# Perceiver block: probabilities scaled on GpSimd, constants in pieces, router searches in parts, and the second cross-attention's entry reordered

## The chip, the cores and the metric

One core of a Trainium2 chip runs the whole kernel in one launch. The metric is the device time of that launch in microseconds, as the median of several runs. Its engines are TensorE (PE; its weight loads are PEld), VectorE (DVE), ScalarE (ACT), GpSimd (POOL) and SyncE (SP), which here only issues transfers. Each works through its own list of instructions in order, and semaphores order them against each other.

## The reference, cut to what matters

A batch of 32 latents of 32 tokens and 256 channels attends to a context of 257 keys per batch. All is float32.

```python
# layer 0
q, k, v = heads(x @ Wq + bq), heads(ctx @ Wk + bk), heads(ctx @ Wv + bv)    # 16 heads of 16
attn = softmax(q @ k.T / sqrt(16) + mask * -1e9)
x = x + (attn @ v) @ Wo + bo              # x normed before the queries
x = x + fft_real(compressed_attention(layernorm(x)))
x = x + experts(layernorm(x))             # router: 8 logits, softmax, top 2, then gates
# layer 1
q, k = rope(rms_norm(heads(x @ Wq.T))), rope(rms_norm(heads(ctx @ Wk.T)))
x = x + softmax(q @ k.T / 4) @ v @ Wo.T
x = x + causal_attention(layernorm(x))    # no weights
x = x + experts(layernorm(x))             # top 2 of 8 logits, softmax over the two
```

## The kernel before, in words

The kernel writes out each engine's list by hand. The 1024 tokens are NT = 8 tiles of 128 rows; a tile holds QB = 4 batches of the data. The time runs: start and first cross-attention (to 211 us), compressed attention with its transforms (to about 303), the first router and experts (to 503), the preparation of the second cross-attention (to 555), its slots (to 758), the causal attention (to about 808), the second router and experts.

**Slots.** `cross(l)` is written four times, once for each engine, and the same function `slots` walks them through (n, j): tile n, batch j. In one slot each engine does its part for several batches, some ahead by a constant (`KEYS_AHEAD`, `DIFF_AHEAD`, 1 for scores and values), some behind (`WEIGH_AHEAD` = -3, `MERGE_AHEAD` = -4). In the first cross-attention TensorE's slot is: scores of the next batch (L738), in slot 0 of a tile the output projection of tile n - 2 (L807), in the last two batches `turn_late` (L759), keys (L675), `weigh` of the batch three back (L788), and values (L716). After each weighing, four small matmuls multiply the reciprocals of the row sums with the identity (L792), which lays them out beside the products in bank 5. ScalarE then copies them to `parts_of` (L1366, function `shared`), and VectorE multiplies the products by them out of the bank (L1748, `merge`).

**Probabilities.** VectorE adds the mask and takes the maxima in two halves (`maxima`, L1701 and L1705); ScalarE computes the exponentials with their sums (`exps`, L1343) into `prob[j % 2]`; VectorE turns them in blocks of 32 in two halves (`flip`, L1726) and then takes the reciprocals (`shares`, L1717). SP stores the turned block to a buffer in memory (`bounce`, L539) once both flips are done, and one slot later loads it back regrouped in four transfers (L546) to `probT`, from where TensorE weighs. The last LATE = 2 batches skip this way: TensorE transposes them (L759), ScalarE and VectorE copy them (L1353, L1736). GpSimd subtracts each batch's last key from the context (`differ`, L2306) and spreads the queries to the two heads of a pair (`spread`, L2312); nothing else of its list hangs on the slots.

**Start.** SP issues both halves of x, the constants up to C_PLACE (1804 columns), the bias vectors, the three weights of the first cross-attention, and the first contexts. TensorE waits for all constants and all three weights before it turns the first normed tiles (L628) and projects the queries (L831).

**Router.** `experts` on TensorE computes the logits of eight tiles into bank 7 (L1115). VectorE waits for all, copies them (L2076), takes the maxima (L2079) and the indices (L2082) tile by tile, copies those (L2084), and goes on to ranks, slots and the tile's experts, which the weight loads, the scatter and the first expert tile wait for.

**Entry of the second cross-attention.** TensorE projects the queries (L855), ScalarE copies them and squares them; VectorE sums the squares (L1857), refines the inverse roots (L1797 to L1799) and rotates the queries (L1861 to L1869); TensorE turns them (L865), ScalarE copies them to `qT` (L1433), GpSimd spreads them. Meanwhile the keys ahead of the first slot go their own way: square (L1286), sum (L1792), norm (L1825), rotation on GpSimd (L2270 to L2274), turned on TensorE (L690), copied by ScalarE (L1296). `slots(..., -1)` begins with slot -1, whose scores are those of batch 0.

## Time and profile before

| | us |
|---|---|
| median of 3 runs | 986.67 (983.42 to 991.39) |
| the profiled execution | 988.23 |
| its span, first to last instruction | 986.4 |
| busy: TensorE / VectorE / ScalarE / GpSimd | 860.6 / 566.6 / 416.1 / 337.0 |
| mean granted clock of TensorE | 0.946 of full |

A stage is read by what its chain waits for. Busy shares of the whole span say little here: TensorE is above 95% in the first cross-attention and near half around the routers.

### The profile page before, as it was taken

The page shows a single profiled execution, that of the slowest core. Times are in us where ns is not written, and L with a number is a line of the kernel's source. Part 1 is how long each engine was busy: PE and PEld are TensorE (multiplying, and loading weights), DVE is VectorE, ACT ScalarE, POOL GpSimd, SP SyncE. Part 2 cuts the span into 40 slices and gives each one's busy share as a digit, 9 for nine tenths or more (in the row PEclk, how much of TensorE's full clock was granted, in tenths as well). Part 3 has the DMA queues.
Part 4 walks back from the last instruction along what each step waited for, and adds up shares of the span by engine and source line. Part 5 has one row for each costly group of instructions (what it writes and reads, how often), then busy time and mean ns, then how long its engine had stood idle before and what let it go on. Part 6 is the DMA issues. An engine that isn't in the chain of part 4 may idle for free.

```text
span 986.4 us, 23669 instructions
## 1 busy us (share of the span) xinstructions
PE 860.6 (87%) x8334; PEld 699.3 (71%) x8334; DVE 566.6 (57%) x1768; ACT 416.1 (42%) x1215; POOL 337.0 (34%) x388
## 2 busy tenths in 40 slices
PE   4999999979795899999996769999978766999992
PEld 2667767755574899999984557666656655999992
DVE  3677877760587611111147698888887767433334
ACT  2666666643232123233235457776665631010100
POOL 0322232001110511111142778988882523311111
PEclk9999999999897999999998789999999966999997
DMA  9488888691000999989551056677564004899984
GB/s 259 138 257 238 243 224 229 200 266 56 1 1 3 343 386 342 336 313 337 221 189 42 23 172 207 200 207 203 170 200 124 3 1 149 326 355 340 318 299 144
DMA packets 99253, 198.77 MB, mean 202 GB/s; under 512 B 21784, under 2 KB 72224, under 8 KB 90336
## 3 DMA queue, kind: packets, MB, share of 16 engines
q1 hardware_dynamic: 92256, 175.83, 55.0%
q10 hardware_dynamic: 3168, 11.58, 4.1%
q0 software_dynamic: 3744, 10.26, 2.7%
q8 instruction: 49, 0.80, 0.3%
q14 instruction: 36, 0.29, 0.1%
HBM read 148.80 MB, written 48.84 MB: 200 GB/s over the span
## 4 chain that ended last, share of the span: by engine, by line
PE 63%; DVE 16%; ACT 7%; issue 6%; DMA 5%; POOL 2%; SPq 1%; DVEq 1%; POOLq 0%; ACTq 0%
PE lower L1156 17%; PE upper L1166 12%; PE upper L716 7%; PE upper L675 6%; ACT arena L1343 3%; PE upper L1129 3%; PE upper L909 2%; DMA arena<-bounce 2%; PE lower L738 2%; PE upper L788 2%; DVE arena L1707 1%; DVE turned_probs L1726 1%; PE upper L831 1%; DVE x L2222 1%; DVE arena L2058 1%
## 5 line engine op out<-in xcount | busy, mean ns | idle before, releaser
L1156 PEld LDWEIGHTS lower<-arena 128*128 128x128 f32 x1472 | 171.2, 192 | 7.0 <-issue 2.7
L1156 PE MATMUL lower<-arena 128*128 128x128 f32 x1472 | 172.2, 275 | 3.9 <-issue 2.3
L2411 POOL DMA_INDIRECT ytok<-arena,dest x46 | 44.1, 959 | 244.6 <-DVE arena L2170 227.9
L716 PE MATMUL upper<-wkv,arena 128*128 128x256 f32 x512 | 126.8, 391 | 0.0
L1166 PE MATMUL upper<-arena 128*128 128x256 f32 x552 | 126.4, 379 | 0.0
L1166 PEld LDWEIGHTS upper<-arena 128*128 128x128 f32 x552 | 101.5, 190 | 11.9
L716 PEld LDWEIGHTS upper<-wkv,arena 128*128 128x128 f32 x512 | 92.7, 190 | 21.4 <-issue 10.9
L1588 ACT ACTIVATE arena<-lower,arena 128x128 f32<-128x128 f32 x184 | 52.5, 368 | 128.4 <-PE lower L1156 128.4
L2306 POOL TENSOR_TENSOR arena<-arena 128x512 f32<-128x512 f32 x64 | 68.0, 1076 | 70.9 <-DMA arena<-in_ctxT_dram 67.8
L1726 DVE STREAM_TRANSPOSE turned_probs<-arena 128x512 f32<-128x512 f32 x120 | 81.0, 694 | 0.6 <-ACT arena L1343 0.6
L1343 ACT ACTIVATE arena<-lower,arena 128x257 f32<-128x257 f32 x128 | 59.0, 475 | 29.3 <-DVE arena L1707 29.2
L675 PE MATMUL upper<-wkv,arena 128*128 128x256 f32 x256 | 66.7, 411 | 4.2 <-ACT arena L1270 4.2
L1594 ACT ACTIVATE arena<-lower 128x512 f32<-128x512 f32 x23 | 13.7, 597 | 127.7 <-PE lower L1156 127.7
L675 PE MATMUL upper<-arena,wkv 128*128 128x257 f32 x256 | 63.4, 391 | 0.8 <-ACT qT L1399 0.8
L1343 ACT ACTIVATE arena<-arena 128x257 f32<-128x257 f32 x128 | 63.2, 498 | 0.0
L675 PEld LDWEIGHTS upper<-wkv,arena 128*128 128x128 f32 x256 | 51.3, 210 | 11.9 <-issue 5.0
L675 PEld LDWEIGHTS upper<-arena,wkv 128*128 128x128 f32 x256 | 46.5, 190 | 16.7 <-issue 9.7
L2170 DVE COPY arena<-upper 128x256 f32<-128x256 f32 x46 | 19.5, 425 | 67.5 <-PE upper L1166 67.5
L2405 POOL DMA_INDIRECT xslot<-arena,slot x32 | 31.2, 976 | 72.4 <-DVE tile_expert L2139 36.0
L2158 DVE COPY arena<-lower 128x256 f32<-128x256 f32 x40 | 16.8, 420 | 66.4 <-PE lower L1140 66.4
L738 PE MATMUL lower<-arena 32*64 32x257 f32 x1024 | 45.0, 407 | 11.2 <-ACT arena L1343 8.3
L1701 DVE CUSTOM_DVE_ANT_0 arena<-lower,negmask 128x257 f32<-128x257 f32 x128 | 49.2, 422 | 8.8 <-issue 8.6
(276 smaller groups left out, 1533.6 us busy)
## 6 DMA issues: line engine op xcount, KB each, us to landing
arena<-in_ew_dram SPq DMA_DIRECT2D x69, 1024.0 KB, 6.9
bounce<-turned_probs SPq DMA_DIRECT2D x60, 512.0 KB, 3.0
arena<-bounce SPq DMA_DIRECT2D x240, 128.0 KB, 3.7
arena<-in_ew_dram SPq DMA_DIRECT2D x23, 512.0 KB, 9.3
arena<-in_ctxT_dram ACTq DMA_DIRECT2D x22, 514.0 KB, 6.1
xslot<-zero SPq DMA_DIRECT2D x2, 2967.0 KB, 18.2
arena<-xslot SPq DMA_DIRECT2D x46, 129.0 KB, 4.5
arena<-in_ctxT_dram SPq DMA_DIRECT2D x10, 514.0 KB, 6.0
```

The source lines that it names most:

```text
L675: ins = mm(o, a, v, start=(c == 0), stop=(c == KC - 1))
L716: ins = mm(bank[4][:, w * D:w * D + D], dctx[k2][:, c, j2, w * P:w * P + P], wkv[l][:, c, D:2 * D], start=(c == 0), stop=(c == KC - 1))
L738: ins = mm(bank[i][64 * c:64 * c + 64, 0:S], xq[k2][rows, c, j2, :, :].rearrange("p e q -> p (e q)"), ktb[j2 % 2][rows, c, :], start=True, ...
L1156: ins = mm(bank[1 + half][:, i * P:i * P + P], ew[k][:, at:at + P], exT[k % 2][:, c, :], start=(c == 0), stop=(c == KC - 1))
L1166: ins = mm(bank[4 + k % 2][:, 0:D], eh[k % 2][:, i, :], ew[k][:, at:at + D], start=(i == 0), stop=(i == nh - 1))
L1343: A(prob[j2 % 2][:, i, :], src, ACT.Exp, bias=negmax[j2 % 2][:, i:i + 1], accum_out=rowsum[j2 % 2][:, i:i + 1]).then_inc(q["probs"], 1)
L1588: ins = A(eh[k % 2][:, c, :], bank[1 + half][:, i * P:i * P + P], ACT.Gelu_apprx_tanh, bias=eb1[k][:, c:c + 1])
L1701: V.tensor_tensor_reduce(prob[p][:, i, :], bank[i][:, 0:S], negmask[:, :], 1.0, float(np.finfo(np.float32).min), ALU.add, ALU.max, rowmax[ ...
L1726: V.transpose(halves[j % 2][:, :, w, :, :].rearrange("p a i q -> p i a q"), prob[j % 2][:, :, w * P:w * P + P].rearrange("p i (a r) -> p i ...
L2306: G.tensor_tensor(dctx[k2][:, :, j2, :], of[:, :, 0:LASTKEY], of[:, :, LASTKEY:S].to_broadcast([P, KC, LASTKEY]), ALU.subtract).then_inc(q ...
L2405: G.indirect_dma_start(out=xslot[l], out_offset=at(i, t), in_=xrow[:, t, :], in_offset=None)\
L2411: G.indirect_dma_start(out=ytok[l], out_offset=bass.IndirectOffsetOnAxis(ap=dest[k][:, 0:1], axis=0), in_=eys[k], in_offset=None).then_inc ...
```

## The change

On GpSimd, `scale` multiplies a batch's probabilities by the reciprocals in two halves ahead of the flips, in the first cross-attention only. The reciprocals are therefore taken ahead of the maxima of their slot and not at its end; flips and late turns wait for `scaled` in place of `probs`; the L792 matmuls, ScalarE's `shared` and the multiply in `merge` go, the last becoming a copy. The constants are loaded in two parts, 178 columns between the halves of x and the rest behind the bias `bo`, with VectorE's wait for the mask covering it; the semaphore `blank` goes, and SP waits for `ln_var` in its place. In the router, the first part of the tiles (`FIRST_PART`: six) keeps bank 7 and the rest goes to bank 3, and VectorE searches each part when it is there; the token column of `xrow` is copied before. At the entry of the second cross-attention, TensorE and ScalarE do the turned keys, keys and values of slot -1 ahead of the first queries' turns; VectorE sums the first queries' squares ahead of a batch's key sums, and ScalarE's roots for them come after its sixth eviction.

```diff
-            sp.dma_start(const[:, 0:C_PLACE], io["const"][:, 0:C_PLACE]).then_inc(const_loaded, 16)
+                if h == 0:
+                    sp.dma_start(const[:, 0:C_CS], io["const"][:, 0:C_CS]).then_inc(const_loaded, 16)
...
                     sp.dma_start(bo_bc[:, :], io["bo"]).then_inc(mask_loaded, 16)
+                    sp.dma_start(const[:, C_CS:C_PLACE], io["const"][:, C_CS:C_PLACE]).then_inc(mask_loaded, 16)
...
-            sp.wait_ge(blank, 1)
+            sp.wait_ge(ln_var, 1)
...
@@ turn_late @@
-                    pe.wait_ge(q["probs"], 4 * b + 4)
+                    if l == 0:
+                        pe.wait_ge(q["scaled"], 2 * b + 2)
+                    else:
+                        pe.wait_ge(q["probs"], 4 * b + 4)
...
@@ weigh @@
-                    for i in range(4):
+                    for i in range(4 * l):
                         ins = mm(to[32 * i:32 * i + 32, P:2 * P], rcp[j1][:, i:i + 1].to_broadcast([P, 32]), ident,
                                  start=True, stop=True)
...
@@ cross(1) on TensorE @@
                     slots(pe, slot, 1 - EARLY, -1)
+                    turn_keys(-1, 1, QB - 1, None)
+                    keys(-1, 1, QB - 1, None)
+                    values(-1, 1, QB - 1, None)
                     pe.wait_ge(q["qrope"], 1)
...
-                    slots(pe, slot, -1)
+                    scores(-1, 1, QB - 1, None)
+                    slots(pe, slot, 0)
...
@@ experts on TensorE @@
-                        ins = mm(bank[7][:, t * E_:t * E_ + E_], xnT[:, c, t * P:t * P + P], rw[:, c, :],
+                        ins = mm(bank[7 if t < FIRST_PART[s] else 3][:, t * E_:t * E_ + E_], xnT[:, c, t * P:t * P + P], rw[:, c, :],
                                  start=(c == 0), stop=(c == KC - 1))
+                    if t == FIRST_PART[s] - 1:
+                        ins.then_inc(ranked, 1)
...
@@ cross(1) on ScalarE @@
+                        if t == 5:
+                            query_roots(0)
                     slots(act, slot, -EARLY, 1 - EARLY)
-                    query_roots(0)
...
                     slots(act, slot, 1 - EARLY, -1)
+                    squares(-1, 1, QB - 1, None)
+                    turned_keys(-1, 1, QB - 1, None)
+                    keys(-1, 1, QB - 1, None)
+                    values(-1, 1, QB - 1, None)
...
-                    slots(act, slot, -1, alone=4)
+                    exps(-1, 1, QB - 1, None, 0)
+                    exps(-1, 1, QB - 1, None, 1)
+                    slots(act, slot, 0, alone=4)
...
@@ flip on VectorE @@
-                    dve.wait_ge(q["probs"], 4 * b + 4)
+                    if l == 0:
+                        dve.wait_ge(q["scaled"], 2 * b + w + 1)
+                    else:
+                        dve.wait_ge(q["probs"], 4 * b + 4)
...
@@ slot on VectorE @@
+                    else:
+                        shares(n, k, j, it)
                     maxima(n, k, j, it, 0)
...
-                    shares(n, k, j, it)
+                    if l == 1:
+                        shares(n, k, j, it)
...
@@ cross(1) on VectorE @@
-                    slots(dve, slot, 3 - SUMS_AHEAD, 1 - EARLY)
-
+                    slots(dve, slot, 3 - SUMS_AHEAD, -EARLY)
+                    norm(-1, 1, QB - 3, None)
+                    queries(0, 1)
+                    sums(-1, 1, QB - 3, None)
                     norm(-1, 1, QB - 2, None)
-                    for step in range(1, 4):
+                    for step in range(2, 4):
                         queries(0, step)
...
@@ experts on VectorE @@
+                for g in range(2):
+                    lo, hi = part(s, g)
+                    dve.wait_ge(ranked, RANKED[l]["logits"][g])
+                    raw = bank[(7, 3)[g]][:, lo * E_:hi * E_].rearrange("p (t e) -> p t e", e=E_)
+                    mine(V.tensor_copy(pr[:, lo:hi, :], raw))
+                    for t in range(lo, hi):
+                        ins = V.max(top[:, t, :], pr[:, t, :])
+                    mine(ins)
+                    for t in range(lo, hi):
+                        ins = V.max_index(topi[:, t, :], top[:, t, :], pr[:, t, :])
+                    mine(ins)
...
@@ cross on GpSimd @@
+                def scale(n, k, j, w):
+
+                    if not there(n):
+                        return
+                    pool.wait_ge(q["recip"], batch(n, j) + 1)
+                    v = prob[j % 2][:, :, w * P:w * P + P]
+                    G.tensor_tensor(v, v, rcp[j].unsqueeze(2).to_broadcast([P, 4, P]), ALU.mult).then_inc(q["scaled"], 1)
...
+                    if l == 0:
+                        scale(n, k, j, 0)
+                        scale(n, k, j, 1)
                     differ(n, k, j, it)
```

## Rows read from the trace of the kernel before

**Rows 1.** Windows: length, busy by engine with counts, granted clock, DMA share, GB/s
```profile
core 0: us, PE busy (x) PEld busy (x) DVE busy (x) ACT busy (x) POOL busy (x), PEclk, DMA share, GB/s
77.00:99.00 22.00, 22.00 (x294) 15.65 (x293) 16.81 (x72) 14.68 (x48) 4.89 (x6) 1.00 0.85 238
```
**Rows 2.** Timeline of TensorE, one slot: start us, us, engine, line, operation, tiles, count
```profile
87.03 0.69 PE L738 MATMUL lower<-arena 32*64 32x257 f32 x16
87.65 2.00 PE L675 MATMUL upper<-arena,wkv 128*128 128x257 f32 x8
89.58 0.65 PE L788 MATMUL upper<-arena,vb 128*32 128x64 f32 x32
90.05 0.40 PE L792 MATMUL upper<-const,arena 128*32 128x128 f32 x8
90.38 1.99 PE L716 MATMUL upper<-wkv,arena 128*128 128x256 f32 x8
```
**Rows 3.** Groups by form, 27 to 211 us: busy, mean ns, idle before, releasers
```profile
L2306 POOL TENSOR_TENSOR arena<-arena 128x512 f32<-128x512 f32 x30 | 30.6, 1041 | 54.6 <-DMA arena<-in_ctxT_dram 54.6
...
L1705 DVE TENSOR_SCALAR arena<-arena 128x2 f32<-128x2 f32 x64 | 18.7, 293 | 2.2
```
**Rows 4.** Timeline, GpSimd beside VectorE near 31 us
```profile
30.89 3.03 POOL L2306 TENSOR_TENSOR arena<-arena 128x512 f32<-128x512 f32 x3
30.91 1.04 DVE L1705 TENSOR_SCALAR arena<-arena 128x2 f32<-128x2 f32 x1
```
**Rows 5.** Chain, timeline; L546's landings over the span, then 110 to 115 us
```profile
115.98 8.69 DMA arena<-bounce
...
124.72 0.65 PE L788 MATMUL upper<-arena 128*32 128x64 f32 x32 [1.68 <-DMA arena<-bounce]
...
DMA to landing us min/median/max: 2.8/3.7/8.7
...
DMA to landing us min/median/max: 5.3/5.7/6.2
```
**Rows 6.** Timeline of the first cross-attention's end
```profile
199.45 1.09 PE L759 MATMUL upper<-const,arena 128*128 128x128 f32 x8
...
208.84 0.29 DVE L1748 TENSOR_TENSOR arena<-upper,arena 128x128 f32<-128x128 f32 x1 [0.40 <-ACT arena L1366]
```
**Rows 7.** Start: timeline, one window from 8 us, and the constants' DMA
```profile
8.28 1.38 DVE L1653 TENSOR_SCALAR xn<-x,ln_mv,ln_rs 128x256 f32<-128x256 f32 x4
...
11.03 1.94 PE L628 MATMUL lower<-const,xn 128*128 128x128 f32 x8 [11.03 <-DMA wo<-in_w0o_dram]
...
13.71 6.65 PE L831 MATMUL upper<-xnT,wq 128*128 128x512 f32 x8 [0.74 <-ACT xnT L1231]
...
8.00:9.00 1.00, 0.00 (x0) 0.00 (x0) 0.93 (x5) 0.00 (x0) 0.00 (x0) 1.00 1.08 407
...
const<-in_const_dram SPq DMA_DIRECT2D x1, 902.0 KB, 6.2
```
**Rows 8.** Timeline of VectorE at the first router
```profile
309.80 0.23 DVE L2076 COPY pr<-upper 128x64 f32<-128x64 f32 x1 [2.49 <-PE upper L1115]
...
311.96 0.18 DVE L2084 CAST topf<-topi 128x16 f32<-128x16 uint32 x1
```
**Rows 9.** Entry of the second cross-attention: timeline, and one window (columns of rows 1)
```profile
542.48 3.30 PE L675 MATMUL upper<-wkv,arena 128*128 128x256 f32 x8
...
545.27 2.12 POOL L2274 TENSOR_TENSOR arena<-arena 128x512 f32<-128x512 f32 x1
...
551.12 1.97 PE L865 MATMUL lower<-const,xn 128*128 128x128 f32 x8 [5.34 <-DVE xn L1869]
...
561.60 0.69 PE L738 MATMUL lower<-arena 32*64 32x257 f32 x16
...
568.77 0.72 POOL L2270 TENSOR_TENSOR arena<-arena,ropew 128x256 f32<-128x256 f32 x1 [0.95 <-DVE arena L1825]
...
548.00:549.00 1.00, 0.00 (x0) 0.00 (x0) 0.96 (x2) 0.00 (x0) 0.53 (x1) 0.87 0.00 0
```

More of the change, by code:

```diff
@@ L1358, in shared @@
                     n1, k1, j1, pair = ahead(n, k, j, it, WEIGH_AHEAD)
-                    if not there(n1):
+                    if l == 0 or not there(n1):
                         return
@@ L1715, in shares @@
                     dve.wait_ge(q["probs"], 4 * b + 4)
-                    after(dve, q["pvw"], b - QB + 1)
+                    if l == 0:
+                        after(dve, q["scaled"], 2 * (b - QB + 1))
+                    else:
+                        after(dve, q["pvw"], b - QB + 1)
                     V.reciprocal(rcp[j], rowsum[j % 2]).then_inc(q["recip"], 1)
@@ L1743, in merge @@
                         return
-                    dve.wait_ge(both_xs["partc"], QB * NT * l + batch(n1, j1) + 1)
+                    if l == 0:
+                        dve.wait_ge(q["pvw"], batch(n1, j1) + 1)
+                    else:
+                        dve.wait_ge(both_xs["partc"], batch(n1, j1) + 1)
                     if j1 == 0:
@@ L2237, in _ @@
             V.memset(keps[:, :], 1e-6 * HD)
-            V.memset(zero[:, :], 0.0).then_inc(blank, 1)
+            V.memset(zero[:, :], 0.0)
             for v in seen + used:
```

32 lines of the change are left out of this document (14 added, 18 removed).

## The prediction

> **What bounds the kernel now.** I read the windows by stage first. In the first cross-attention, 27 to 211 us of the 986.4, a stretch of 22 us (four slots) has no gap on TensorE at all, while VectorE is busy 16.8 us and GpSimd 4.9 us [rows 1]. So a TensorE instruction removed there is worth its place in the queue, as long as nothing else becomes longer than a slot. The timeline of one slot gives the places: scores at 87.03, keys at 87.65, weighing at 89.58, the turned reciprocals (L792) at 90.05, values at 90.38, the next scores 5.28 us after the first [rows 2]. The other stages that the change touches are not steady ones: the start, where TensorE does nothing until 11.03; the two routers, where it waits for VectorE's searches; the entry of the second cross-attention, where it waits for the queries' norm and rotation. There the timeline is read for which wait ends last.
>
> **The scaling on GpSimd.** Removed on TensorE: four matmuls a batch (x8 in the rows, as each fp32 one leaves two records). What they occupy is start to start, 90.05 to 90.38, so 0.33 us and not the 0.40 that the row shows as duration [rows 2]. Of 32 batches, 27 weighings stand in slots that TensorE bounds (0 to 26): 27 x 0.33 = 8.9 us. ScalarE loses its copy of the reciprocals and VectorE's multiply becomes a copy of the same size out of PSUM; neither bounds, so nothing for them.
> Added on GpSimd: two multiplications of 128x512 a batch, the shape of the difference, 1.04 us each [rows 3]. With the 4.9/4 = 1.2 us a slot that it has now, that is about 3.3 us of a slot of 4.95: it fits. GpSimd no longer runs ahead of the others: the difference now stands behind two scalings, and ScalarE's context loads wait for it. Laid out from the rows, the last difference of a group ends near 4.3 us in its slot, before ScalarE asks; worth nothing unless GpSimd is a further 0.6 us late.
> What is behind the new wait: VectorE's transposes (flips) wait for a scaled half; behind them stand SP's store and the regrouping loads, and the next slot's reciprocal. Reciprocal, then 2.1 us of scaling: meanwhile VectorE runs the two maxima, about 2 us. Flips end some 0.3 to 1.1 us later in their slot than now.
> VectorE and GpSimd also block each other. A tiny TENSOR_SCALAR (L1705, two elements) takes 0.17 us, but 1.04 when it starts 0.02 us after a GpSimd multiplication, and it is released as that one ends [rows 4]. The Trainium skill, SBUF — State Buffer, section "Who interferes with whom", calls the shared port pair an exclusive lock: whoever issues first has it for the whole instruction. The trace agrees in that row. There are two such instructions a slot. At best they meet nothing, at worst both wait a whole operation, 1.7 us more a slot. I take half an operation each, less what the mean of 0.29 already holds: +0.8 us. The join's three two-input operations (four slots apart) add perhaps 0.15 a slot. VectorE has 16.8/4 = 4.2 us a slot and comes to 5.1; TensorE, with its output projection, has 22/4 = 5.49 now and 5.16 then. VectorE stays under it, barely.
>
> **The regrouping loads.** The last of four was issued at 115.98, and TensorE wanted it at 123.04 (124.72 less the idle 1.68): 7.1 us allowed. Landings are 3.7 in the median, 5.3 to 6.2 in the stretch with context loads, at most 8.7, and the 8.7 is the one that cost 1.68 us [rows 5]. Two shorter slots take 0.66 from what is allowed, later flips another 0.3 to 1.1: 5.3 to 6.1 are left, level with the slow landings. One group in four slots meets these. I charge 0.2 us in each of seven and 0.5 for later flips ahead of the first weighing: -1.9 us. Ends: nothing, and -8 (7 x 1.1).
>
> **The drain.** The two last batches are turned on TensorE directly behind scores and values, at 199.45 without a gap, with no transpose or bounce between [rows 6]. They now wait for reciprocal and scaling, 2.2 us after the last exponential, so TensorE stands 1.4 us for batch 30 and 2.3 for batch 31. Four removed reciprocal turns at 0.33 to 0.45 and ScalarE's copy with its handshake (0.40 idle ahead of the last multiply) repay 2.1 to 2.5 in the last chain, and the rest of the wait lay ahead of the bounce wait at 206. Sum +0.3, ends -2 and +1.
>
> **Constants in pieces.** TensorE starts at 11.03, released by the last of three weight loads, which queue behind 902 KB of constants [rows 7]. Only 178 of 1804 columns (89 KB) stay ahead: 813 KB at the 407 GB/s of that stretch are 2.0 us. The second bound is VectorE: its first normed rows start at 8.28, the first pair is done near 9.0, and the second half of x now lands 0.3 later. So TensorE starts at 9.2 to 9.4: -1.7. The matmuls at 13.71 take 0.83 us each for 512 columns, where 257 columns take 0.25 later [rows 2, 7], so they run at well under full pace; if the rise stays where it is in time, the work brought forward runs slow and half the gain is lost. I take 1.4; ends 0.5 and 2.0. The rest of the constants comes behind mask and bias and ahead of the first maximum, and the wait for `blank` ended with a memset of the first 2 us: nothing for both. What covers the constants is that VectorE has no score before TensorE's first keys, past 27; uncovered they would cost their own 2.0 us.
>
> **The searches in parts.** The copy of the logits starts at 309.80, behind the last matmul, the indices' copy at 311.96: 2.16 us, 0.23 for the copy and 1.93 for eight maxima and eight searches, on a chain where TensorE, GpSimd and the weight loads all wait [rows 8]. Six of eight tiles now go ahead while VectorE idles (2.49 us before the copy). Left behind the last matmul: the copy, a quarter of the rest (0.5) and a handshake, about 0.9 us. -1.2 at each of two routers: 2.4 us; ends 1.8 and 2.8.
>
> **The second cross-attention's entry.** Turned keys, keys and values of slot -1 now stand ahead of the queries' turns. They wait for GpSimd's rotation, which ends at 547.39 (545.27 + 2.12); the queries are ready at 551.12 [rows 9]. TensorE has a hole of 5.34 us there. The granted clock falls in the window at 548 (mean 0.87), after some 3 us without matmuls, to its lower level (1.2 of 2.4 GHz), at which TensorE resumes [rows 9]. If the early work keeps it up, it costs 1.9 + 1.9 from [rows 2] and 0.7 for the turns, 4.5 us, ends at 552.0, and the queries' turns, now fast, end where they did; scores of slot 0 then wait for the exponentials alone, 558.9 in place of 561.60: -2.7. If the clock falls anyway, the same eight records take 3.30 as at 542.48, the whole over 7 us, and those scores come at 562.4: +0.8. What is late next: GpSimd, busy without a gap from 553.8 to 567.8, whose rotation at 568.77 can move up by 0.95 at most [rows 9], and VectorE's own half of the queries. The squares' sum moved up on VectorE ends two us sooner, but ScalarE's root now stands ahead of two evictions and the squares of batch 4, which the next sum and norm wait for, so the refinement behind them moves by 0.4 at most. I take -0.8; ends +1 and -2.5. Past it the second cross-attention keeps its slots.
>
> **Sum.** 8.9 - 1.9 + 0.3 + 1.4 + 2.4 + 0.8 = 11.9 us saved. The profiled execution took 988.23 us (span 986.4), so 976.3; the median of the runs shown, 986.67, lies 1.6 lower, which gives 974.8. I say **975.0**, its own range 969 to 981.
>
> **Rivals.** (1) The round trip of the probabilities becomes the limit. For it: [rows 5], 5.3 to 6.1 allowed against 5.3 to 6.2. Against it: three slots of four land in 3.7. It eats 8 us of the 8.9 rather than 1.9: 981 (979 to 985). Chance 0.23. (2) Slower: the lock. If each slot's two TENSOR_SCALARs wait whole operations, VectorE needs 4.2 + 1.7 + 0.15, about 6.1 us a slot against 5.49 now: 0.6 x 30 = 18 us more, less 4.6 of the other parts: 1000 (990 to 1005). It decides from 5.49 us of VectorE a slot. Against it: after a late reciprocal, maximum (0.86) and scaling (1.04) end nearly together, so the waits shrink by themselves. Chance 0.07. (3) Everything pays: full early start, no bounce waits, the clock kept: 967 (963 to 970). Chance 0.12. (4) The edit does nothing in the first cross-attention, as 0.33 us are hidden behind ScalarE's copies: excluded nearly, since TensorE has no gap there; 983, 0.02. My forecast keeps 0.56.
>
> **Chances.** This kernel's runs spread by 8 us, so about 1% is what a measurement tells from none. Faster by over 1% means below 976.8: two thirds of the forecast's 0.56 and all of rival 3, and a little of rival 1, 0.54. Within 1%: the rest of the forecast, rivals 1 and 4, 0.39. Slower, 0.07. The range, 966 to 985, leaves out rival 2, the fast edge of rival 3 and the rim of rival 1.
>
> **What would show it.** A period of 4.95 us between scores in plain slots and 5.8 in the one with the output; L792 gone in the first stage; GpSimd's multiplications at 1.04 to 1.1; VectorE's TENSOR_SCALAR with a mean between 0.3 and 0.7; idle TensorE ahead of weighing, released by the bounce, 2 to 4 us in all; TensorE's first transpose at 9.3; 0.9 us from last logits to the indices' copy; keys and values of slot -1 between 547 and 552 at full clock. The forecast is wrong if VectorE has no idle time in the first stage, or if bounce waits come every slot.

## The result, and the profile after

The changed kernel took **981.44 us** in the median (976.05 to 985.69, 19 runs) against 986.67 (19 runs): ratio 0.9943, 95% interval 0.9926 to 0.996. That is 5.6 us saved (3.9 to 7.3), where 11.9 were forecast. The time lies in the stated range of 966 to 985, and 0.4 us outside the leading forecast's own 969 to 981. The profiled execution's span is 981.5 us against 986.4, at a mean granted clock of 0.939.

How far ahead of the kernel before each milestone is, from the timelines of TensorE (batches are counted from 0, as in the code):

| milestone | before | after | ahead |
|---|---|---|---|
| first scores of the first cross-attention | 29.15 | 27.48 | 1.67 |
| scores of batch 31 | 198.83 | 190.36 | 8.47 |
| last output projection | 210.77 | 207.90 | 2.87 |
| first turned rows of the next layer norm | 216.26 | 211.47 | 4.79 |
| router 1, first matmul on the chosen experts | 312.84 | 307.39 | 5.45 |
| biases, the second cross-attention's start | 504.16 | 498.40 | 5.76 |
| scores of batch 8 there | 608.93 | 603.34 | 5.59 |
| router 2, first matmul on the chosen experts | 820.75 | 814.48 | 6.27 |

One line of the table is the news: 5.6 us vanish between batch 31's scores and the last output.

**A plain slot.** Timeline of TensorE, changed kernel (start us, us, engine, line, operation, tiles, count); it answers [rows 2]:

```profile
81.52 0.65 PE L793 MATMUL upper<-arena,vb 128*32 128x64 f32 x32
82.10 1.99 PE L717 MATMUL upper<-wkv,arena 128*128 128x256 f32 x8
84.02 0.69 PE L739 MATMUL lower<-arena 32*64 32x257 f32 x16
```

The reciprocal turns are gone, but from weighing to values it is now 0.58 us, where 0.47 and 0.33 stood in [rows 2]. The slot, from one start of scores to the next, is 5.06 us in the median, not 4.95; one with an output projection is 5.92.

**VectorE**, groups by form, 27 to 211 us (busy us, mean ns, idle before them and its releasers), to be laid beside [rows 3]:

```profile
L1722 DVE TENSOR_SCALAR arena<-arena 128x2 f32<-128x2 f32 x64 | 26.0, 406 | 2.2
...
L1737 DVE RECIPROCAL arena<-arena 128x4 f32<-128x4 f32 x32 | 5.6, 176 | 11.3 <-ACT arena L1354 11.2
```

The small operation's mean went from 293 to 406 ns, and the reciprocal now waits for the exponentials; VectorE still idles for 40 of the 182 us from 27 to 209. Over four slots from 75.0 to 96.1 us it is busy 17.6 us, 4.4 a slot.

**The drain**, timelines of TensorE, GpSimd and VectorE, in order of time; it answers [rows 6]:

```profile
190.36 0.69 PE L739 MATMUL lower<-arena 32*64 32x257 f32 x16
190.69 2.04 POOL L2352 TENSOR_TENSOR arena<-arena 128x512 f32<-128x512 f32 x2 [2.01 <-DVE arena L1737]
192.78 1.09 PE L763 MATMUL upper<-const,arena 128*128 128x128 f32 x8 [1.74 <-POOL arena L2352]
195.11 1.06 DVE L1670 TENSOR_SCALAR xn<-x,ln_mv,ln_rs 128x256 f32<-128x256 f32 x3
196.41 0.61 DVE L1788 SCALAR_TENSOR_TENSOR arena<-arena,const,vlast 128x128 f32<-128x128 f32 x2
197.06 0.48 DVE L1793 SCALAR_TENSOR_TENSOR arena<-arena,const 128x256 f32<-128x256 f32 x1
197.46 0.17 DVE L1737 RECIPROCAL arena<-arena 128x4 f32<-128x4 f32 x1
197.71 2.04 POOL L2352 TENSOR_TENSOR arena<-arena 128x512 f32<-128x512 f32 x2 [4.98 <-DVE arena L1737]
199.80 1.97 PE L763 MATMUL upper<-const,arena 128*128 128x128 f32 x8 [3.42 <-POOL arena L2352]
201.70 1.08 PE L793 MATMUL upper<-arena 128*32 128x64 f32 x32
202.56 1.08 PE L793 MATMUL lower<-arena 128*32 128x64 f32 x32
```

TensorE stands twice for GpSimd's scaling, 1.74 and 3.42 us. The second wait is longer because batch 31's reciprocal comes at 197.46, though ScalarE's last exponential ended at about 196.0: on VectorE it stood behind three normed rows, the merge (the copy of the products out of the bank) and the join (the operations of L1788 and L1793 that complete a tile). Afterwards the turns take 1.97 instead of 1.09, and the four weighings follow each other in 0.85 us instead of about 0.45: TensorE came out of the wait at its lower granted level (0.50 in the windows from 200 to 204 us, 1.00 again from 206).

**The start** answers [rows 7]:

```profile
9.37 1.94 PE L629 MATMUL lower<-const,xn 128*128 128x128 f32 x8 [9.37 <-DVE xn L1670]
12.05 6.63 PE L836 MATMUL upper<-xnT,wq 128*128 128x512 f32 x8 [0.74 <-ACT xnT L1242]
```

VectorE's normed rows now release the first turns, at 9.37, and the half-pace stretch (8 in 6.63) moved along with them: the 1.7 us are still there at the first scores. That it moved along is no rule: with the same start these eight matmuls take from 5.26 to 6.70 us in the other kernels below, and their first scores come between 26.2 and 28.9 us, against 28.8 to 29.4 with the old start.

**Router 1**, timeline of VectorE, and **router 2**, timeline of TensorE; [rows 8]:

```profile
305.62 0.17 DVE L2115 COPY pr<-lower 128x16 f32<-128x16 f32 x1 [2.16 <-PE lower L1124]
306.51 0.17 DVE L2122 CAST topf<-topi 128x16 f32<-128x16 uint32 x1
...
814.48 0.69 PE L1131 MATMUL upper<-chosen,const 128*128 128x64 f32 x2 [1.88 <-DVE chosen L2128]
821.11 6.59 PE L1140 MATMUL upper<-qT,arena 128*128 128x128 f32 x32 [5.51 <-DVE qT L2187]
```

From the last copy to the indices 0.89 us instead of 2.16, and at the second router TensorE waits 1.88 us instead of 3.08. There the next group, 6.59 us against 6.04, gives half a microsecond back: the granted clock (0.50 to 1.00) rises 5.8 us after its start instead of 4.7.

**The entry** answers [rows 9]; TensorE, VectorE and GpSimd:

```profile
541.61 2.90 PE L676 MATMUL upper<-wkv,arena 128*128 128x256 f32 x8
543.04 1.22 DVE L1899 TENSOR_TENSOR xn<-outT,qT 128x1024 f32<-128x1024 f32 x1
546.07 1.04 PE L873 MATMUL lower<-const,xn 128*128 128x128 f32 x8
547.92 1.18 POOL L2357 TENSOR_TENSOR arena<-qT,const 128x256 f32<-128x256 f32 x2 [6.20 <-ACT qT L1449]
549.25 0.69 PE L739 MATMUL lower<-arena 32*64 32x257 f32 x16 [2.15 <-POOL arena L2357]
552.85 1.16 PE L739 MATMUL lower<-arena 32*64 32x257 f32 x16 [2.90 <-ACT arena L1354]
555.52 3.62 PE L676 MATMUL upper<-wkv,arena 128*128 128x256 f32 x8
```

These are the spread of the queries on GpSimd (547.92) and the scores of batches 0 (549.25) and 1 (552.85). Batch 1's scores are 8.75 us ahead of before, 3 us more than the biases were. Batch 2's come at 561.63 against 566.26, 4.63 ahead, and at batch 8 the lead is the 5.6 us it was at the biases.

### The profile page after: what moved, and what is told of

Read it like the earlier page. It is cut to its first block, busy times and chain, and to the rows that moved or that the text cites. A ratio compares the mean times of both kernels' runs of the same rounds, so it can differ in the third digit from the quotient of the medians.

```text
span 981.5 us, 23207 instructions
## 1 busy us (share of the span) xinstructions
PE 860.5 (88%) x8078; PEld 700.5 (71%) x8078; DVE 577.0 (59%) x1770; ACT 410.9 (42%) x1183; POOL 401.5 (41%) x452
## 4 chain that ended last, share of the span: by engine, by line
PE 60%; DVE 18%; ACT 7%; issue 6%; DMA 5%; POOL 2%; SPq 1%; DVEq 1%; POOLq 0%; ACTq 0%
PE lower L1167 17%; PE upper L1177 12%; PE upper L676 5%; PE upper L717 5%; ACT arena L1354 4%; PE upper L1140 3%; PE upper L918 2%; DMA arena<-bounce 2%; DVE turned_probs L1749 2%; PE upper L793 2%; DVE arena L1724 2%; PE lower L739 1%; PE upper L812 1%; PE upper L836 1%; DVE x L2259 1%
## 5 line engine op out<-in xcount | busy, mean ns | idle before, releaser
L717 PE MATMUL upper<-wkv,arena 128*128 128x256 f32 x512 | 127.7, 392 | 0.0
L717 PEld LDWEIGHTS upper<-wkv,arena 128*128 128x128 f32 x512 | 93.4, 191 | 18.8 <-issue 5.6
L2352 POOL TENSOR_TENSOR arena<-arena 128x512 f32<-128x512 f32 x64 | 65.4, 1044 | 70.2 <-DVE arena L1737 69.0
L2343 POOL TENSOR_TENSOR arena<-arena 128x512 f32<-128x512 f32 x64 | 68.4, 1071 | 14.8 <-DMA arena<-in_ctxT_dram 11.4
L676 PE MATMUL upper<-wkv,arena 128*128 128x256 f32 x256 | 69.1, 422 | 3.9 <-ACT arena L1281 3.9
L1612 ACT ACTIVATE arena<-lower 128x512 f32<-128x512 f32 x23 | 13.7, 597 | 129.0 <-PE lower L1167 129.0
L676 PEld LDWEIGHTS upper<-wkv,arena 128*128 128x128 f32 x256 | 52.9, 216 | 12.1 <-issue 4.6
L2201 DVE TENSOR_TENSOR arena<-lower,arena 128x512 f32<-128x512 f32 x23 | 15.9, 692 | 67.5 <-PE lower L1167 67.5
```

What stands on the lines that cost most here:

```text
L676: ins = mm(o, a, v, start=(c == 0), stop=(c == KC - 1))
L717: ins = mm(bank[4][:, w * D:w * D + D], dctx[k2][:, c, j2, w * P:w * P + P], wkv[l][:, c, D:2 * D], start=(c == 0), stop=(c == KC - 1))
L2343: G.tensor_tensor(dctx[k2][:, :, j2, :], of[:, :, 0:LASTKEY], of[:, :, LASTKEY:S].to_broadcast([P, KC, LASTKEY]), ALU.subtract).then_inc(q ...
L2352: G.tensor_tensor(v, v, rcp[j].unsqueeze(2).to_broadcast([P, 4, P]), ALU.mult).then_inc(q["scaled"], 1)
```

## The experiments

All ratios are against runs of the kernel before on the same chip, whose median was 986.67, 987.27 and 984.24 us in the three sets; so ratios are compared, not times. The distances of the profiled executions, in us; *slots* is from the scores of batch 4 to those of batch 31, *drain* from there to the last output and to the first turned rows, *entry* from the biases to batch 8's scores:

```
                   ratio (95% interval)      start  slots   drain          entry
before                                       11.03  151.76  11.94  17.43  104.77
changed kernel     0.9943 (0.9926-0.996)      9.37  144.96  17.54  21.11  104.94
scaling_only       0.9962 (0.9941-0.9982)    11.40  145.64  16.42  19.99  105.09
others_only        0.9963 (0.9946-0.998)      9.70  150.94  11.77  16.05  104.80
no_entry           0.9943 (0.9923-0.9963)     9.33  145.56  16.40  19.97  105.42
late_unscaled      0.9928 (0.99-0.9955)      10.09  144.95  14.46  18.03  104.77
clock_filler       0.9954 (0.9929-0.998)      9.50  146.05  16.44  20.01  105.59
recip_first        0.9915 (0.9882-0.9948)     9.32  145.77  15.03  18.60  105.31
reduce_negate      0.992  (0.9895-0.9945)     9.17  143.31  15.64  19.21  105.06
dummy_turns        one run                    9.22  150.84  17.07  21.38  105.14
turns_first        0.994  (0.9925-0.9956)     9.56  145.91  15.00  18.57  102.91
before_reduce      1.0004 (0.999-1.0019)     11.11  148.94  12.26  19.15  105.76
late_filled        0.9888 (0.9866-0.991)     10.68  143.26  13.50  17.07  104.31
recip_turns_neg    0.9896 (0.9878-0.9915)     9.44  143.19  15.17  18.74  102.90
```

Kernels that have a stage in common show how far a distance moves by itself: the start by 1.5 us, the slots by 1.1, the drain by 1.1 to 2.5 (with the clock in it), the entry by 1.0. The drain matters most: changed kernel, scaling_only, no_entry, clock_filler and turns_first have the same instructions there, and take 17.54, 16.42, 16.40, 16.44 and 15.00 us to the last output. So the profiled execution of the changed kernel shows the longest of five. The theory to test: a set of turns is worth 0.22 us, the drain returns what the slots gain, and the entry returns its own.

### The change in two halves

The first kernel has only the edits marked below, the second only the others.

```
 scaling_only:  + G.tensor_tensor(v, v, rcp[j]...to_broadcast([P, 4, P]), ALU.mult)   (and its waits, blank)
                - the four reciprocal matmuls, ScalarE's copy, the multiply (l == 0)
 others_only:   constants in pieces, searches in parts, the entry's order
```

> The kernel before with the scaling on GpSimd alone (the start, the searches and the entry stay as they were). Leading theory: a removed reciprocal turn is worth 0.22 us and not 0.33, and the drain of the last two batches gives about 4 us back; so the slots after the first weighing become shorter by about 5.9 us, the last output of the first cross-attention comes some 1 to 2 us earlier than before, and the whole takes 984 to 986 us against 986.7 (ratio 0.997 to 1.000). Rival that the lost time is elsewhere (in the entry or the router): 980 to 982, ratio near 0.994.

> The kernel before with everything but the scaling: constants in pieces, searches in parts, the entry of the second cross-attention reordered. Leading theory: 1.7 us from the start, 1.3 us from each of two routers, nothing from the entry, so 982.5 us against 986.7 (ratio 0.9957), most of the whole gain of the change. Rival that the entry is worth its 0.8 us and something later takes time back: 981.5 to 982, with the entry's milestones earlier by 0.8 us. Rival that the gain is the scaling's: 985 to 986.

Measured: 0.9962 and 0.9963, 3.7 us each. The halves together give 7.4 where the whole gives 5.6, which the intervals allow. others_only came out as expected (4.2). scaling_only is better than the leading theory had it; its milestones are the theory's: batches 4 to 31 are 6.1 us shorter, the drain 4.5 longer at the last output and 2.6 longer at the turned rows. So the scaling is worth about half of the 7.3 us that the forecast gave it (8.9 - 1.9 + 0.3), and the loss is in the drain. The timed ratio alone would fit the rival of 980 to 982 us as well as the leading theory's 984 to 986; it is the milestones that decide.

### A set of turns, alone

```
+ for i in range(4 if l == 0 else 0):
+     ins = mm(to[32 * (i % 4):32 * (i % 4) + 32, P:2 * P], ident[:, 32 * (i % 4):32 * (i % 4) + 32], ident, ...)
                                                                # read by nothing
```

> The changed kernel with four matmuls of 128x32 by 128x128 back on TensorE after each weighing of the first cross-attention, as the reciprocal turns were, their products read by nobody. It measures what a set of turns is worth with the scaling left on GpSimd. If a set is worth 0.22 us (5.28 to 5.06), the slot is 5.28 again and batch 0's to batch 31's scores take 162.9 + 6 = 169 us. If it is worth 0.33 as the forecast had it and 0.11 was lost to something else the change does, the slot is 5.39 and the distance 172 to 173.

Timeline of TensorE:

```profile
81.38 0.65 PE L793 MATMUL upper<-arena,vb 128*32 128x64 f32 x32
81.85 0.40 PE L797 MATMUL upper<-const 128*32 128x128 f32 x8
82.18 1.99 PE L717 MATMUL upper<-wkv,arena 128*128 128x256 f32 x8
```

The median plain slot is 5.28 us, as before the change, with the whole scaling on GpSimd. The distances 0.47 and 0.33 of [rows 2] are back, and without the turns they are 0.58 together. So 0.11 us of the 0.33 belongs to the end of the weighing, which the turns cover. A set costs **0.22 us**, and nothing of the slot was lost to GpSimd or VectorE.

### The last two batches unscaled

```
 turn_late:  wait probs          (in place of scaled)
 weigh:      for i in range(4 if l == 1 or late(n1, j1) else 0)      + its wait for recip
 shared, merge, scale:  late batches as in the kernel before
```

> The changed kernel, but the last two batches of the first cross-attention keep the four reciprocal turns on TensorE and are not scaled by GpSimd. Leading theory: the waits of 1.74 and 3.42 us for GpSimd ahead of the late turns shrink to under 0.5 us each, the clock does not fall, two times four turns come back (0.4 us), and the last output comes 3.5 to 5 us earlier, so 976.5 to 978 us. Rival that the last batches wait for the rows and the merges of VectorE and not for the scaling: the waits stay, named for another engine, and the time is within 1 us of the changed kernel's 981.4.

Timeline of TensorE, and the chain of waits (start us, us, what) just before:

```profile
197.69 0.65 PE L790 MATMUL upper<-arena 128*32 128x64 f32 x32 [1.58 <-DMA arena<-bounce]
199.56 1.08 PE L790 MATMUL lower<-arena 128*32 128x64 f32 x32 [1.21 <-DMA arena<-bounce]
200.38 1.11 PE L790 MATMUL lower<-turned_probs,vb 128*32 128x64 f32 x32
```

```profile
190.60 2.93 DMA bounce<-turned_probs
...
195.89 3.53 DMA arena<-bounce
```

The waits for GpSimd are gone and the drain is 14.46 us, 3 less than in the changed kernel, but 2.5 more than before. Part of the 3 us is the clock: the same drain as the changed kernel's takes 15.00 to 16.44 us in other executions. Neither theory had what is late next: the regrouping of batch 29, flipped by 190.58 and landed at 199.42. Before, its flip ended 1.3 us ahead of batch 31's scores; scaled, 0.4 ahead. After the two waits TensorE again runs at its lower level, to about 203 us. The output comes 3.1 us earlier, where 3.5 to 5 were expected; the ratio, 0.9928 against 0.9943, agrees in sign, but the intervals do not separate the two.

### The reciprocal ahead of merge, join and rows

```
 def slot(n, k, j, it):                       # VectorE, last slot of l == 0
+    shares(n, k, j, it)                      # ahead of merge and join
     merge(...); join(...)
+    ln_scale(1, 0); ln_rows(1, 0, FIRST_PART[1])   # all six rows; taken out of slots j == 2 and j == 3
```

> The changed kernel, but in the last slot of the first cross-attention VectorE takes the reciprocal of batch 31 ahead of that slot's merge and join and of the layer norm's rows. Leading theory (the reciprocal stood on the path behind them, 195.95 to 197.46): the second wait for the scaling falls from 3.42 to about 2 us and the first output comes 1.4 us earlier, so 979.5 to 980.5 us against 981.4. Rival that the regroup landings of batches 28 and 29 end last there anyway: the wait moves from GpSimd to the DMA and the first output gains under 0.5 us, time 981 to 981.5. Rival that the layer norm's first rows, now later, end last: 981.4 or more, with the gain lost at the transposes of the first rows.

Timelines of TensorE, VectorE and GpSimd:

```profile
196.50 0.18 DVE L1737 RECIPROCAL arena<-arena 128x4 f32<-128x4 f32 x1 [1.46 <-ACT arena L1354]
196.75 2.09 POOL L2358 TENSOR_TENSOR arena<-arena 128x512 f32<-128x512 f32 x2 [3.59 <-DVE arena L1737]
196.89 2.10 DVE L1788 SCALAR_TENSOR_TENSOR arena<-arena,const,vlast 128x128 f32<-128x128 f32 x2
198.90 1.09 PE L763 MATMUL upper<-const,arena 128*128 128x128 f32 x8 [2.08 <-POOL arena L2358]
202.80 0.66 PE L793 MATMUL upper<-turned_probs,vb 128*32 128x64 f32 x32 [1.17 <-DVE turned_probs L1759]
```

The second wait fell from 3.42 to 2.08 us, and batch 31's turns start 8.11 us behind the last scores, where they start at 9.44 to 9.46 in the five kernels that share the changed kernel's drain. So the place of the reciprocal was the cause of 1.3 to 1.4 us of the wait, as said. It comes back at 202.80: the join's pair takes 2.10 us beside GpSimd's scaling, where it took 0.61 alone, so the rows and the copy of the turned halves behind it are late. The Trainium skill, SBUF — State Buffer, section "Who interferes with whom", says that a VectorE instruction with two SBUF inputs contends for the shared port pair with a GpSimd one that reads SBUF, and that the one that holds it keeps it to its end; the 2.10 against 0.61 agrees.

The drain is 15.03 us, 2.5 less than in the changed kernel, but most of that is the clock and not the order. TensorE is at full clock after the wait here (turns in 1.09 us). It is so in turns_first too (a kernel of the section on the entry), which has the changed kernel's drain with the reciprocal in its old place:

```profile
193.16 1.11 PE L763 MATMUL upper<-const,arena 128*128 128x128 f32 x8 [1.74 <-POOL arena L2352]
195.20 3.12 PE L717 MATMUL upper<-wkv,arena 128*128 128x256 f32 x8
200.19 1.09 PE L763 MATMUL upper<-const,arena 128*128 128x128 f32 x8 [1.87 <-POOL arena L2352]
203.33 1.10 PE L812 MATMUL upper<-wo,arena 128*128 128x256 f32 x4
```

There the clock fell behind the first wait and was back before the second, and the first output comes 12.60 us behind the last scores (190.73). In recip_first it comes at 12.59: at full clock the 1.3 us are spent again on the late copy. Where the clock is low behind the second wait the reorder does gain: 12.73 in recip_turns_neg below, 13.97 to 14.91 in the four with the old order. The ratio, 0.9915, is the better one, but its interval (0.9882 to 0.9948) holds the changed kernel's 0.9943.

### The negation without the slowed operation

```
- V.tensor_scalar(negmax[p][:, two], rowmax[p][:, two], -1.0, None, ALU.mult)
+ V.tensor_reduce(negmax[p][:, two], rowmax[p][:, two].unsqueeze(2), AX_X, ALU.max, negate=True)
```

> The changed kernel with the negation of the row maxima done by a VectorE reduction over one element in place of the tensor-scalar operation, whose mean grew from 293 to 406 ns while GpSimd works. If the shared port is not on the path, VectorE is busy some 3 to 8 us less in the first cross-attention and the time stays within 1 us of 981.4. If the slowed operation had a part in the slot (5.06 us instead of the 4.95 expected), the slot falls to 4.95 to 5.0 and the time to 978 to 979.

> The kernel before with the negation of the row maxima done by the VectorE reduction. If its gain in the changed kernel (two milestones: fourth to 31st batch 144.96 to 143.31 us, and a median of 978.6 against 981.4) comes from GpSimd's scaling slowing the tensor-scalar operation, there is little to gain here, where GpSimd works 31 us of the stage: fourth to 31st batch within 0.7 us of 151.8, time within 1 us of 986.7. If VectorE's length was on the path in the kernel before too, it gains 1.5 to 2.5 us here as well.

Groups by form in 27 to 211 us, changed kernel with the reduction:

```profile
L1722 DVE TENSOR_REDUCE arena<-arena 128x2 f32<-128x2 f32 x64 | 9.9, 155 | 2.2
```

155 ns in place of 406, the same mean as in the kernel before with this edit. The Trainium skill, SBUF — State Buffer, section "Who interferes with whom", has it that a tensor reduction never contends with GpSimd on trn2; 155 ns with and without the scaling agree. The plain slot stays 5.06 us: the lock is not on its path. What shrinks is the rest. From batch 4 to batch 31 it takes 8.3 to 9.4 us more than 27 plain slots in all kernels with the tensor-scalar operation, the one before among them, and 6.4 to 6.7 us more in the four with the reduction. (Some 6 us of this are the seven slots with an output projection.) So the slowed operation held up some slots, for 1.6 to 3 us in all, before the change as well as after, and the scaling added nothing to it. Where it did so can be read from TensorE's waits: with the tensor-scalar operation it waits two to six times ahead of weighings in these slots, 2.8 to 3.8 us in all, for the regrouped probabilities from the bounce (one wait of 1.76 us, in others_only, is put down to VectorE's reciprocal instead). With the reduction it waits once, at the first weighing, for 0.8 to 1.4 us. So what the operation cost shows up as waits for the round trip of the probabilities. In the changed kernel the last regrouped batch is flipped 0.5 us ahead of batch 31's scores, with the reduction 1.0 us. The first reading of before_reduce missed: it allowed 0.7 us in the slots, and 2.8 came (2.0 against others_only). That did not reach its timed runs (1.0004, 0.999 to 1.0019). In its profile 0.3 us are lost at the last output, 1.7 at the first turned rows and 1.0 in the entry; why the timed runs show no gain is open. For the changed kernel 0.992 against 0.9943 is not a proof of more than the milestones.

### The entry: order, clock, or chain

Three kernels: the reorder undone; matmuls that nothing reads in TensorE's two gaps; the query turns ahead of the third batch's values.

```
 clock_filler:  + 8 x mm(bank[5][:, 0:D], ident, wkv[l][:, 0, 0:D])    ahead of scores of batch 0
                + 11 x the same                                        ahead of scores of batch 1
 turns_first:   keys(-1, 1, QB - 1); [query turns]; values(-1, 1, QB - 1); scores(-1, 1, QB - 1)
                (ScalarE's copies in the same order)
```

> The changed kernel with the entry of the second cross-attention as it was before. Leading theory: the reorder is worth nothing over the whole (3 us ahead at the second batch's scores, given back at the third while TensorE's granted clock is at its lower level), so 980.9 to 981.9 us, as the changed kernel. Rival that the reorder is worth its 0.8 us: 982.2. Rival that its gaps cost more than they bring: 980 or less.

> The changed kernel with matmuls added whose products nothing reads: 8 of 128x256 on TensorE ahead of the scores of the second cross-attention's first batch, and 11 between them and the second batch's, in the gaps of 2.15 and 2.90 us. If the reorder's gain at the second batch (3 us) is given back because TensorE is granted 1.2 GHz after those gaps, the clock stays at 1.00, the key and value work of 3.62 and 2.77 us takes 1.89 and 1.89, the third batch's scores come 2.5 to 4 us earlier in their distance from the biases, and the time falls from 981.4 to about 979. If GpSimd's rotations (busy 2.00 of every 2 us there) are the limit, the matmuls become faster but wait for them: the third and fourth batches come within 0.5 us of where they are, and the time stays at 981 to 982.

> The changed kernel, but in the entry of the second cross-attention the value products of the third batch stand behind the query turns on TensorE, and their copy behind the copies of the turned queries on ScalarE. In the changed kernel the normed queries were ready at 544.26 us and their turns began at 546.07, behind that batch's keys and values. Theory: the entry goes by the chain from the turned queries over GpSimd's spread, the first two batches' scores, maxima and exponentials to VectorE, and GpSimd works without a gap from the spread on; so the turns 1.7 us earlier bring the spread, the scores and the ninth batch 1.3 to 1.8 us forward (its distance from the biases falls from 104.8 to about 103.3), and the time from 981.4 to about 980. Rival that the clock sets the entry: the spread comes earlier, but the third batch keeps its distance of 63 us and the ninth its 104.8; time unchanged.

no_entry: 0.9943, the same ratio; batch 8 stands 105.42 us behind the biases against 104.94, within the 1.0 that this distance moves. The reorder is worth nothing that can be measured.

clock_filler, timeline of TensorE:

```profile
550.07 5.02 PE L882 MATMUL upper<-wkv,const 128*128 128x256 f32 x22
...
556.13 1.89 PE L676 MATMUL upper<-wkv,arena 128*128 128x256 f32 x8
565.51 0.69 PE L739 MATMUL lower<-arena 32*64 32x257 f32 x16 [1.10 <-ACT arena L1358]
```

The filling was twice too long (11 matmuls are 22 records, 5.02 us for a gap of 2.90) and delayed batch 1 by 3.3 us against the biases. It still answers the question: the clock stayed up, the keys took 1.89 instead of 3.62 us, batch 2 came 0.85 us earlier than in the changed kernel, and by batch 3 ScalarE was the releaser and the lead was gone. Full clock at the third batch's keys, even with the earlier scores of batch 2, brings nothing here.

turns_first, timelines of TensorE and GpSimd:

```profile
535.68 3.46 PE L676 MATMUL upper<-wkv,arena 128*128 128x256 f32 x8
538.98 1.04 PE L872 MATMUL lower<-const,xn 128*128 128x128 f32 x8
539.85 1.89 PE L717 MATMUL upper<-wkv,arena 128*128 128x256 f32 x8
540.83 1.18 POOL L2357 TENSOR_TENSOR arena<-qT,const 128x256 f32<-128x256 f32 x2 [4.75 <-ACT qT L1448]
542.16 0.69 PE L739 MATMUL lower<-arena 32*64 32x257 f32 x16 [0.42 <-POOL arena L2357]
```

In the changed kernel the queries were ready at 544.26 (VectorE, 543.04 + 1.22) and turned at 546.07. Here they are turned at once, GpSimd's spread comes 1.5 us earlier against the biases, and batch 8 is 2.0 us closer to them (102.91); recip_turns_neg shows the same 102.90. GpSimd fits this: from the spread on it goes through three batches with one gap of 0.63 us in both kernels, and in the kernel before with one of 0.95, so the rotations keep their distance from the spread whatever TensorE does between (the third is done 18.96, 18.78 and 18.77 us behind the spread's start in before, changed kernel and turns_first). By this the entry's length is the time to the spread plus that chain; no run moves the chain itself. In the changed kernel the spread starts 49.52 us behind the biases, before it was 49.64: the reorder had moved it by nothing. The timed ratio (0.994) does not show the 2 us above its interval.

### The edits together

```
 late_filled:      late batches unscaled + reduction + turns first
                   + 3 and 2 matmuls that nothing reads, ahead of the first two weighings after the last slot
 recip_turns_neg:  reciprocal first + reduction + turns first
```

> The changed kernel with four edits: the last two batches unscaled with their reciprocal turns, three and two matmuls that nothing reads ahead of the first two weighings after the last slot of the first cross-attention (in the waits of 1.58 and 1.21 us for the regroup landings), the reduction for the negation, and the query turns ahead of the third batch's values. Theory: the landings still end the two waits, so the first output comes 11 us after the last scores and not 12.0, because the clock stays at 1.00; with 2.2 us of the reduction, 2.9 of the drain and 1.5 of the entry the time is 974.5 to 976.5. Rival that the low clock does not come from the gaps: the drain stays at 12.0 and the time at 976 to 977.5.

> The changed kernel with three edits: the reciprocal of batch 31 ahead of the merge, join and rows, the reduction for the negation, and the query turns ahead of the third batch's values. Against late_filled it tells whether the drain is better with the last batches scaled or unscaled. Theory: the waits for the scaling are 1.74 and 2.0 us, the first output comes 12.6 us after the last scores, 1.5 us later than in late_filled, and the time is 976.5 to 978.

late_filled, timeline of TensorE:

```profile
195.92 0.65 PE L793 MATMUL upper<-arena 128*32 128x64 f32 x32 [0.79 <-DMA arena<-bounce]
196.51 1.56 PE L783 MATMUL lower<-wkv,const 128*128 128x256 f32 x6
198.00 0.65 PE L793 MATMUL lower<-arena 128*32 128x64 f32 x32
199.64 0.65 PE L793 MATMUL lower<-turned_probs,vb 128*32 128x64 f32 x32
```

I had placed the fillings one weighing too late: the first wait (batch 28) stayed empty and was 0.79 us this time, the first filling lay in the second wait, and the second, 1.1 us ahead of batch 30, lay in the way. The weighings take 0.65 us again. That the fillings did it is not shown: the reduction brought the last regrouped flip 0.6 us earlier too (1.04 us ahead of batch 31's scores against 0.44), the weighings of batches 28 and 29 start 0.8 and 0.6 us earlier behind the last scores than in late_unscaled, and the clock in this drain also differs between executions of the same instructions. The first output comes 11.07 us after the last scores, as expected, against 12.04 unfilled, 14.91 in the changed kernel and 12.60 in turns_first at full clock. The ratio is 0.9888; the other one's is 0.9896, at the good edge of what was expected, with its first output 12.73 us behind the last scores (12.6 expected); its second wait was 2.09 us, and behind it the clock was low, where it had stayed up behind 2.08 in recip_first:

```profile
196.58 1.08 PE L793 MATMUL upper<-arena 128*32 128x64 f32 x32
```

The two do not differ by more than their intervals; both beat the kernel before, and the changed kernel's whole interval (from 0.9926) lies above theirs. In late_filled the entry took 104.31 us and not 102.9: at batch 3 it has the same lead as the two others with this order (66.0 to 66.1 us behind the biases, the changed kernel 67.9), but from batch 5 to batch 6 it has 12.0 us where they have 10.6. Why is open.

## Why the prediction was wrong, by its own steps

- **The scaling, 27 x 0.33 = 8.9.** Where it goes was right: plain slots are as much shorter as TensorE's queue is, and no other engine took over. The size was wrong. Start to start is not what a group costs when it covers the end of the one ahead of it; a set is worth 0.22, 27 of them 5.9.
- **The regrouping loads, -1.9.** Wrong the other way. Waits of the weighings for the bounce in the slots come to 2.8 us in the changed kernel and 3.8 before, and at the first weighing the idle time fell from 2.09 to 0.84 us. Batches 4 to 31 are 6.8 us shorter and the forecast had 7.0: two misses that cancel. Rival 1, the round trip as limit of the slots, did not occur, though the measured 981.4 us lies on its number (981, 979 to 985): the 8 us that it took from the slots are not missing there, so its number came out by another cause. The reduction takes most of these waits away (0.8 to 1.4 us are left). The round trip sets the end only in the drain, once the scaling is out of the way.
- **The drain, +0.3.** This step failed and cost the forecast most: -5.6 at the last output, -3.7 at the first turned rows (between them the kernel before idles 1.76 us ahead of L891, and others_only 0.55, for no reason that the profile names; the changed kernel does not). The waits were named (1.4 and 2.3) and came as 1.74 and 3.42, 1.5 us more. I counted the scaling from the last exponential and left out that the reciprocal stands on VectorE behind three rows, merge and join (1.3 to 1.4 us of wait, shown by recip_first). Against these waits stood 2.1 to 2.5 us for the missing turns and ScalarE's copy, and the bounce wait of 1.05, some 3.2 to 3.6 in all; with waits of 3.7 that makes -0.5 to -0.1, not the +0.3 of the sum. From batch 31's turns to the first output it was 5.25 us before, and 3.14 in turns_first at full clock: 2.1 were repaid. In the changed kernel's profile it was 5.47, since TensorE came out of 3.42 us without work at its lower level. So at full clock the drain costs 3.1 us at the first output (12.60 against 9.52), and the clock adds up to 2.3, differently from one execution to the next; the forecast had no term for it.
- **Constants in pieces, 1.4.** Right, and 0.3 too low: 1.7 us in these two profiles, where the rise of the rate moved along. In the other kernels that rise comes sooner or later, so the 1.7 has luck in it.
- **The searches, 2.4.** 1.3 at router 1 and 1.2 at router 2 as worked out; 0.5 of the second goes to the clock, in most kernels with this edit (from the chosen experts to the first expert's matmul 13.7 to 13.9 us in eight, 12.7 in three, 13.2 in the three without it).
- **The entry, 0.8.** Wrong: 0. I had named GpSimd as what is late next and let only its wait of 0.95 bound the gain. What I had not costed is that the early keys and values stand ahead of the queries' turns, so that VectorE's 1.1 us of lead turn into 0.7 us of delay (turned 47.67 us behind the biases against 46.96), and nothing is left of it at the spread. Nor was the clock kept up: the keys took 2.90 us at 541.61 and 3.62 at 555.52, where 1.89 is full clock.
- **Rival 2, the lock.** The operation became slower, within the 0.3 to 0.7 us that I gave it, and it took nothing from the plain slot. Its condition, 5.49 us of VectorE a slot, was not met: 4.4 came, where even the forecast had 5.1, as two operations at 406 ns instead of 293 add 0.23 us and not 0.8.

The sum with the measured terms is 6.8 + 1.7 - 3.7 + 2.5 - 0.5 + 0 = 6.8 us. The profiled spans differ by 4.9, the timed runs by 5.6. The 1 to 2 us between are not attributed: stages that no edit touches differ by up to 4 us from one profiled execution to the next (router 1 to the biases: 190.3 to 194.3 us in the fourteen kernels; 191.3 before and 191.0 in the changed kernel).

## What to carry to other kernels

Price the removal of a group in an engine's queue by the distance between its neighbours with and without it, or by putting a dummy of it back; its own start to start contains the tail of what stands ahead. Where work is moved from a saturated engine to an idle one, the last iterations of the loop pay the new engine's latency in full: go through the drain instruction by instruction, with each engine's queue order, and exempt the last iterations if the old way is cheaper there. A reorder brings only what it takes from the chain that sets the end; here that was the queries' turns and GpSimd behind them, and not TensorE's idle time.

## What the runs showed of the hardware

- Four matmuls of 128x32 by 128x128 directly behind 32 weighing matmuls cost 0.22 us, though 0.33 lies between their start and the next group's.
- A TensorE wait of 3.42 us left the next 5.5 us of work at the lower granted level (weighings 0.85 us apart for 0.45), and two waits of 1.58 and 1.21 left some 3 us there. The length of a wait does not settle it: the same 1.74 us ahead of batch 30's turns left the clock up in the changed kernel and down in reduce_negate (turns 1.76 us for 1.09) and turns_first (weighing 1.08 for 0.65). A wait of 2.08 left it up in recip_first, one of 2.09 down in recip_turns_neg (weighing 1.08).
- Two join operations on VectorE took 2.10 us while GpSimd ran 2.09 us of multiplications, and 0.61 without. A reduction of two elements took 155 ns in both kernels where the tensor-scalar operation took 293 and 406.
